# Fillers at a stage border, another order around the last chunk, and share rows in the last stage of an eight-core decoder kernel

## The diff under test

- Stage 1, last chunk: both halves of the convolution of the last chunk are done together, and the mean of the last chunk comes ahead of the residual products of the chunk before it. ScalarE and VectorE take the squares of that chunk later, inside the last body. GpSimd's angle steps are divided over two bodies.
- Border: ten fillers after the last MLP product of stage 1, and ten ahead of stage 2's first scores.
- Stage 6: the shares (8 columns per token) are turned once into rows, as a high part and a low part in rows 0 to 7 and 32 to 39; each expert's share is then spread by one wide product with a selecting column. The share of the last expert goes to a bank of `up_ps` and is copied by ScalarE; VectorE weighs the last expert straight from its PSUM bank. The twelve fillers ahead of the centring go, the total is centred without the last two experts' outputs, which are centred by themselves, and the table load of ScalarE comes ahead of the last squares.

```diff
--- before.py
+++ after.py
@@ -301,8 +301,10 @@
                     for k in (2 * n - 2, 2 * n - 1):
                         coming.split_high(pool.tensor_copy, pool, k)
                         coming.split_low(pool, k)
+                    if n == LAST - 3:
+                        path.angles(pool)
                 elif n == LAST - 2:
-                    path.angles(pool)
+                    path.wrapped_angles(pool)
                 else:
                     keys.fill(pool)
                     keys.fill_q(pool)
@@ -396,13 +398,15 @@
                 mm.then_inc(mlp_joined, 1)
 
             def body(n, earlier, later):
-                mean(n)
                 if later:
+                    mean(n)
                     project_gate(n + 1)
                 if not earlier:
                     join_mlp()
                 if later:
                     convolve(n + 1, 0)
+                    if n + 1 == LAST:
+                        convolve(n + 1, 1)
                 else:
                     path.centre_o(pe, centre, gate_ps[:, 1, W // 2:])
                     keys.project(pe, centre, (conv_ps[:, 0], conv_ps[:, 1]), gate_ps[:, 0], gate_ps[:, 1])
@@ -412,7 +416,9 @@
                 if n == 0:
                     pe.wait_ge(fc_split, 3)
                 fc(n)
-                if later:
+                if n + 1 == LAST:
+                    mean(LAST)
+                elif later:
                     convolve(n + 1, 1)
                 if n == 0:
                     pe.wait_ge(mlp_copied, 2)
@@ -421,6 +427,8 @@
                     pe.wait_ge(y_log_ready, LAST)
                     keys.project_q(pe, g, mean_ps[:], 0)
                 mlp(n)
+                if not later:
+                    keep_warm(pe, g, fc_ps[:], 10)
 
 
             pe.wait_ge(conv_loaded, 32)
@@ -450,6 +458,11 @@
                 act.wait_ge(y_log_ready, n + 1)
                 act.activation(rstd[:], rstd[:], ACT.Exp, scale=-0.5).then_inc(rstd_ready, 1)
 
+            def squares_of(n):
+                act.wait_ge(y_ready, n + 1)
+                act.activation(squares_parts[1][:], y_ps[:], ACT.Square, bias=y_bias[:, 0:1]).then_inc(squares_high, 1)
+                act.activation(squares[:], y_ps[:], ACT.Square, bias=y_bias[:, 0:1]).then_inc(squares_ready, 1)
+
             def body(n, earlier, later):
                 act.wait_ge(c_ready, n + 1)
                 act.activation(sq_parts[1][:], c[:], ACT.Square).then_inc(sq_high, 1)
@@ -457,6 +470,7 @@
                 if later:
                     gates(n + 1)
                 else:
+                    squares_of(n - 1)
                     path.sines(act)
                 load_ln_exp(nc, act)
                 if earlier:
@@ -467,11 +481,8 @@
                 act.activation(rs[:], rs[:], ACT.Exp, scale=-0.5).then_inc(rs_ready, 1)
                 act.wait_ge(scaled_ready, n + 1)
                 act.activation(s_fc[:], rs[:], ACT.Silu, bias=fc_bias[:, 0:1]).then_inc(s_ready, 1)
-                if not later:
-                    return
-                act.wait_ge(y_ready, n + 1)
-                act.activation(squares_parts[1][:], y_ps[:], ACT.Square, bias=y_bias[:, 0:1]).then_inc(squares_high, 1)
-                act.activation(squares[:], y_ps[:], ACT.Square, bias=y_bias[:, 0:1]).then_inc(squares_ready, 1)
+                if n + 1 < LAST:
+                    squares_of(n)
 
             act.wait_ge(gate_loaded, 16)
             act.copy(gate_w[1][:], w_gate).then_inc(gate_high, 1)
@@ -512,13 +523,16 @@
             def body(n, earlier, later):
                 dve.wait_ge(mean_ready, n + 1)
                 dve.tensor_tensor(c[:], h[:], mean_ps[:, None, :].to_broadcast([P, 2, W]), ALU.subtract).then_inc(c_ready, 1)
-                if earlier:
+                if earlier and later:
                     low_squares(n - 1)
                 dve.wait_ge(sq_ready, n + 1)
                 split_low(dve, sq_parts[0][:], sq[:], sq_parts[1][:]).then_inc(sq_low, 1)
                 if later:
                     hidden(n + 1, 0)
+                if n + 1 == LAST:
+                    hidden(n + 1, 1)
                 if not later:
+                    low_squares(n - 1)
                     keys.high_k(dve, conv_ps[:, 0], 0, 0)
                     keys.low_k(dve, conv_ps[:, 0], 0, 0)
                 if earlier:
@@ -930,6 +944,8 @@
                 pe.wait_ge(keys.mask_ready, 2)
             pe.wait_ge(v_copied[0], 4)
             pe.wait_ge(keys.out_copied, 2)
+            if chunk_count > 1:
+                keep_warm(pe, g, o_ps[:], 10)
             scores(0, 0, 0)
             scores(0, 1, 0)
             chunks(body)
@@ -1206,6 +1222,10 @@
             mm.then_inc(self.down_ready, 1)
 
     def down(self, pe, k):
+        self.down_high(pe, k)
+        self.down_low(pe, k)
+
+    def down_high(self, pe, k):
         self.loaded(pe, k, "down")
         self.wait(pe, self.y_ready, k - 1)
         out = self.y_ps[:, k % 2]
@@ -1213,6 +1233,9 @@
             pe.wait_ge(self.high_ready, 2 * k + m + 1)
             for part, weight in enumerate(self.weights.part("down", self.order[k], m)):
                 pe.matmul(out, weight, self.h_high[:, k % 2, m], start=(m == 0 and part == 0), stop=False)
+
+    def down_low(self, pe, k):
+        out = self.y_ps[:, k % 2]
         for m in range(2):
             pe.wait_ge(self.low_ready, 2 * k + m + 1)
             mm = pe.matmul(out, self.weights.part("down", self.order[k], m)[1], self.h_low[:, k % 2, m], start=False, stop=(m == 1))
@@ -1646,6 +1669,8 @@
     NR, NS = 8, 2
     NE = NR + NS
     TT = W // P
+    LOW_ROW = 32
+    ROWS = LOW_ROW + NR
     with ExitStack() as ctx:
         def sb(name, shape, dt=F32):
             return ctx.enter_context(nc.sbuf_tensor(tag + name, shape, dt))
@@ -1669,18 +1694,26 @@
         higher = sb("higher", [P, TT, NR, NR])
         ties = sb("ties", [P, TT, NR, NR])[:]
         rank = sb("rank", [P, TT, NR])
-        share = sb("share", [P, TT, NR])
+        share = sb("share", [P, TT, ROWS])
+        share_rows = sb("share_rows", [ROWS, W], F32R)
+        select = sb("select", [ROWS, NR], F32R)
         total = sb("total", [P, W])
 
         logits_ready, logits_copied, logits_turned = sem("logits_ready"), sem("logits_copied"), sem("logits_turned")
         v_step = sem("v_step")
         shifted, exp_ready = sem("shifted"), sem("exp_ready")
+        zeroed, selected, rows_turned, rows_high, rows_split, share_copied = (
+            sem("zeroed"), sem("selected"), sem("rows_turned"), sem("rows_high"), sem("rows_split"), sem("share_copied"))
         token_share_ready, share_ready, weighed, summed = sem("token_share_ready"), sem("share_ready"), sem("weighed"), sem("summed")
         stored = g["stored"]
         centred_sum = sem("centred_sum")
         HW = W // 2
         y_halves = (ex.gate_ps[:, 0, 0:HW], ex.gate_ps[:, 1, 0:HW])
         norm = Norm(nc, sb, sem, g, centred_sum, y_halves, (ex.up_ps[:, 0, 0:HW], ex.up_ps[:, 1, 0:HW]))
+
+        def share_bank(k):
+            return ex.up_ps[:, 0] if k == NE - 1 else shares_ps[:, k % 2]
+
         block = ctx.enter_context(nc.Block())
 
         @block.sync
@@ -1693,21 +1726,41 @@
         @block.gpsimd
         def _(pool):
             ex.split_x_low(pool)
+            pool.memset(share[:], 0.0).then_inc(zeroed, 1)
             for k in range(NE):
                 ex.low(pool, k)
 
         @block.tensor
         def _(pe):
+            def turn_shares():
+
+                pe.wait_ge(token_share_ready, 1)
+                for t in range(TT):
+                    mm = pe.transpose(shares_ps[0:ROWS, 0, t * P:(t + 1) * P], share[:, t], ident[:])
+                mm.then_inc(rows_turned, 1)
+
             def spread_share(k):
 
-                if k >= NS:
-                    if k >= NS + 2:
-                        pe.wait_ge(weighed, k - NS - 1)
-                    pe.wait_ge(token_share_ready, 1)
-                    for t in range(TT):
-                        mm = pe.matmul(shares_ps[:, k % 2, t * P:(t + 1) * P], share[:, t, order[k]:order[k] + 1].to_broadcast([P, P]), ident[:],
-                                       start=True, stop=True)
-                    mm.then_inc(share_ready, 1)
+                if k < NS:
+                    return
+                if k == NS:
+                    pe.wait_ge(selected, 1)
+                    pe.wait_ge(rows_split, 1)
+                if k == NE - 1:
+                    pe.wait_ge(ex.h_ready, 2 * NE)
+                elif k >= NS + 2:
+                    pe.wait_ge(weighed, k - NS - 1)
+                pe.matmul(share_bank(k), select[:, order[k]:order[k] + 1].to_broadcast([ROWS, P]), share_rows[:],
+                          start=True, stop=True).then_inc(share_ready, 1)
+
+            def centre_part(value, start=False, stop=False):
+
+                for half, out in enumerate(y_halves):
+                    if stop:
+                        pe.wait_ge(weighed, NR + half)
```

(93 more changed lines are left out.)

## The program it belongs to

```python
# stage 1 (L0_attn): gated convolution and MLP
p = hidden_states @ in_proj_w.T
h, gate = p[..., :I], silu(p[..., I:])
h = (causal_conv(h, conv_w) + conv_b) * gate
m = silu(_layernorm(h, ln_g, ln_b) @ fc_w.T + fc_b) @ cproj_w.T + cproj_b
out = (m + h) @ out_w.T

# stage 2 (L0_xattn): attention of x on ctx, 16 heads of 8
softmax(q @ k.T / sqrt(8)) @ v @ wo + bo

# stage 6 (L1_ffn): 8 routed and 2 shared SwiGLU experts, top 2 of the routed
scores = softmax(x @ gate_w + gate_b)
weights, indices = top_k(scores, 2)
expert(x) = (silu(x @ w1 + b1) * (x @ w2 + b2)) @ w3 + b3
out = mean(shared experts) + sum(weights * routed[indices])
```

## Where the time went without the edit

| | before |
|---|---|
| time, median of 3 runs | 658.07 us (653.96 to 659.77) |
| profiled execution, its own time | 661.12 us |
| its span on the slowest core (core 0) | 659.1 us |
| spans of the 8 cores | 644.8 to 659.1 us |
| mean granted TensorE clock, core 0 / core 3 | 0.947 / 0.969 |
| TensorE (PE) busy | 580.6 us, 88% |
| VectorE / ScalarE / GpSimd busy | 396.2 / 331.7 / 195.4 us |

### One profiled run, no edit

The page is one execution under the profiler, slowest core; times in us unless marked ns, Lnnn a source line. Parts: engine busy times, 40 slices in busy tenths (PEclk is TensorE's granted clock), DMA queues, the critical chain, the costliest instruction groups (busy, mean ns, idle before and its releaser), DMA issues. The chain is left out here.

```text
span 659.1 us, 11114 instructions; the slowest of 8 cores (644.8 to 659.1 us)
## 1 busy us (share of the span) xinstructions
PE 580.6 (88%) x4471; PEld 414.5 (63%) x4471; DVE 396.2 (60%) x708; ACT 331.7 (50%) x562; POOL 195.4 (30%) x164
## 2 busy tenths in 40 slices
PE   4899999847999999998999896888799995988996
PEld 2677777625667666676566553455488772555884
DVE  1655555578677677774278746799666622423455
ACT  3376677734667766665355427000033513555663
POOL 1345776660001000000035352022622102443552
PEclk9999999969999999999899998799867997899999
DMA  8900000002111221110000014000000000200000
GB/s 219 298 20 2 0 1 0 1 11 47 31 36 38 45 49 27 35 22 1 1 1 0 1 26 167 0 1 0 1 2 2 3 2 4 81 1 1 0 1 16
DMA packets 23090, 19.72 MB, mean 30 GB/s; under 512 B 18368, under 2 KB 20160, under 8 KB 22144
## 3 DMA queue, kind: packets, MB, share of 16 engines
q1 hardware_dynamic: 23040, 19.03, 11.2%
HBM read 15.09 MB, written 0.26 MB: 23 GB/s over the span
## 5 line engine op out<-in xcount | busy, mean ns | idle before, releaser
L835 PE MATMUL s_s_ps<-s_Kbd,s_Qbd 128*128 128x512 f32 x216 | 64.1, 435 | 19.9 <-DVE s_E L1035 10.7
L966 ACT ACTIVATE s_E<-s_E 128x1024 f32<-128x1024 f32 x36 | 38.1, 1059 | 73.6 <-DVE s_E L1035 73.6
L1033 DVE TENSOR_REDUCE s_top<-s_s_ps 128x16 f32<-128x1024 f32 x36 | 44.1, 1224 | 39.1 <-PE s_s_ps L835 24.9
L1268 POOL TENSOR_TENSOR s_h<-s_u,s_a 128x512 f32<-128x512 f32 x16 | 20.2, 1281 | 143.7 <-ACT s_u L1237 143.7
L835 PEld LDWEIGHTS s_s_ps<-s_Kbd,s_Qbd 128*128 128x128 f32 x216 | 40.9, 204 | 32.5 <-issue 20.9
L862 PEld LDWEIGHTS s_o_ps<-s_Vbd,s_PT 128*64 128x64 f32 x1152 | 36.5, 138 | 17.6 <-ACT s_PT L996 13.3
L1035 DVE TENSOR_TENSOR s_E<-s_s_ps,s_top 128x1024 f32<-128x1024 f32 x36 | 44.1, 1224 | 1.2
L862 PE MATMUL s_o_ps<-s_Vbd,s_PT 128*64 128x18 f32 x1152 | 40.1, 212 | 3.8 <-ACT s_PT L996 3.8
L2273 ACT ACTIVATE s_share<-s_E 128x128 f32<-128x128 f32 (+7 forms) x8 | 5.5, 690 | 72.7 <-DVE s_E L2401 72.7
L996 ACT COPY s_PT<-s_t_ps 128x512 f32<-128x512 f32 x72 | 38.2, 583 | 7.2 <-PE s_t_ps L849 6.9
L849 PE MATMUL s_t_ps<-ident,s_E 128*128 128x128 f32 x288 | 39.2, 279 | 0.0
(11 more groups left out here) (475 smaller groups left out, 1488.5 us busy)
## 6 DMA issues: line engine op xcount, KB each, us to landing
s_Kbd<-s_K SPq DMA_DIRECT2D x112, 32.0 KB
s_C<-in_ctxT SPq DMA_DIRECT2D x9, 256.0 KB, 2.9
others<-in_xT SPq DMA_DIRECT2D x1, 1792.0 KB, 14.4
s_raw_experts<-in_s_gate SPq DMA_DIRECT2D x1, 1280.0 KB, 8.0
s_raw_experts<-in_s_up SPq DMA_DIRECT2D x1, 1280.0 KB, 10.6
s_raw_experts<-in_s_down SPq DMA_DIRECT2D x1, 1280.0 KB, 5.9
s_w_down<-in_s_down SPq DMA_DIRECT2D x1, 1024.0 KB, 12.7
s_raw_experts<-in_s_gate SPq DMA_DIRECT2D x1, 1024.0 KB, 13.4
```

What stands on the lines that cost most here:

```text
L835: mm = pe.matmul(s_ps[:, b], Qbd[u][:, q, at], Kbd[:, u, k, at], start=(q == 0), stop=(q == k == 1 and not masked))
L966: act.activation(E[:, pr % 2], E[:, pr % 2], ACT.Exp, scale=DH ** -0.5).then_inc(exp_ready, 1)
L1033: dve.tensor_reduce(top[:, e], s, AX_X, ALU.max).then_inc(top_ready, 1)
```

## A guess before measuring

Each changed place lies on a path that sets the end, since all stages end at a barrier of all engines. 2.2 + 1.0 + 3.1 + 3.3 = 9.6 us, less waits 9, giving 649 us, range 644.5 to 654.5.

## On the chip

The kernel now needs 1.1% less time.

| | before | after |
|---|---|---|
| time, median of 6 runs | 658.91 us (653.96 to 661.36) | 651.91 us (647.15 to 658.45) |
| profiled execution, its own time | 661.12 us | 650.16 us |
| spans of the 8 cores | 644.8 to 659.1 us | 637.6 to 648.4 us |
| mean granted clock of the slowest core | 0.947 | 0.952 |

The ratio is 0.9887, 95% interval 0.984 to 0.9934: 7.4 us faster (4.3 to 10.5). It leaves out the slow run after the change, 658.45 us, in which the four cores of one half of the chip showed a lower clock than the others; the medians include it and differ by 7.0 us. The time after lies in the forecast range; it moved by less than the 9 us forecast.

A forecast was written before the change was run, and what follows sets the result against it.

The forecast's parts named there:

- The loop of the last stage: Stage 6 loop, bound by TensorE: one wide product replaces eight share passes in six rounds, 3.1 us gained.
- one wide product takes about 0.23: Stage 6 loop: one wide product takes about 0.23 us against 0.82 for eight share passes, 0.6 us per round.
- The 0.5 us charged for turning the shares once: Stage 6: turning the shares once costs about 0.5 us, taken off the loop's 3.6 us to give 3.1.
- The tail of the last stage: Stage 6 tail: twelve fillers and ScalarE's copy go, 2.2 us; table load off the path, 1.1; together 3.3 us.
- The table load: Stage 6 tail: the table load of 1.28 us moves off the path, counted as 1.1 us gained.
- The order of stage 1: Stage 1, last chunk: GpSimd's low halves of h come about 3 us earlier for the mean; 1.0 us gained.
- the charge of about 2 us for what now lies in between: Stage 1: mean ahead of chunk 6's residuals, its squares between on ScalarE; 1.0 us taken of about 3 us earlier.
- The border: Border of stages 1 and 2: fillers keep the clock up for the first two groups of scores, 2.2 us gained.
- most of 2 x 1.45 us counts: Border: VectorE waits for both first score groups, so most of their 2 x 1.45 us saving counts, taken as 2.2.
- The way to the other side: Slowest core: fillers and denser products bring further lower-clock stretches, about 662 us; slower by over 1% given 0.03.

## Afterwards

### Why the prediction was right in the whole and off in three of its terms

The main cause of the measured 7.4 us is the last stage: its part of the change alone, put into the kernel before, brought the stage from 65.2 to 61.1 us on all eight cores and the kernel to a ratio of 0.9927. The other order of stage 1 gives 2.3 us in stage 1, and stage 2, with the fillers at the border and the effect of the new order on it, another 0.9. The forecast was 9 us, in terms of 3.1 + 3.3 for the last stage, 1.0 for stage 1 and 2.2 for the border, less a little. Three of four terms were mis-sized: two came out 2.0 and 1.3 us smaller, one 1.3 us larger, and that the time came this near the forecast is in that part luck.

- **The loop of the last stage (forecast 3.1 us, measured 1.1).** Here each expert's share is spread over the partitions by one wide product in place of eight passes. The step that failed is "one wide product takes about 0.23" us: with what it holds up around it, it cost 0.4 us more, and a round fell from 5.03 to 4.76 us only. The 0.5 us charged for turning the shares once held: 6 x 0.27 - 0.5 = 1.1. The wide product has 40 rows among neighbours of 128, and its weight load started after 0.36 us of idle time of the weight loader, in every round and on all eight cores, the next one after 0.24. With the same product on 128 rows, the rest zeros, a round took 4.35 us and the loop 3.5 us less than before: the forecast's size, and nothing but the row count differs. Where two such products of 40 rows follow one another, at the end of the loop, the second load has no idle time before it. The Trainium skill, "TensorE: Matmul & The Clock Gate", section "Architectural detail: the array is 16× 32×32, not 1× 128×128", says that TensorE's queue can take weight loads ahead of products in flight; in this stage the trace agrees where both tiles have 128 rows or both have 40, and not between 40 and 128. The same page, section "Step-by-step: what each phase is for", says that a load's time goes by columns, not rows; the trace agrees: 0.18 us for 40 rows, 0.19 for 128. What was lost is the overlap, not a longer load.
- **The tail of the last stage (forecast 3.3, measured 3.0).** The size is right, its split is not shown. The forecast was 2.2 us for the twelve fillers in front of the centring (1.5) and ScalarE's copy of the last expert (0.7), and the way from the last hidden product to the first residual fell from 8.56 to 6.42 us, 2.1. But in the kernel before the total was summed at 649.99 us and the centring behind the fillers began at 650.72, so the fillers alone held it up for 0.7 us at most, an estimate from these two rows. The rest would then come from the copy and from the new order of the centring, which takes the total without the last two experts and was given no term; no run took the three apart. The table load was forecast at 1.1 us and measured 0.87: put back behind the squares it brought the end part from 6.00 to 6.87 us. It costs less than its 1.28 us since ScalarE, with the table loaded, waits 0.36 us for the variance.
- **The order of stage 1 (forecast 1.0, measured 2.3).** The mechanism held: the last chunk's mean came 3.6 us earlier (3 in the forecast), since the second half of its convolution and GpSimd's low parts did. The step that failed is the charge of about 2 us for what now lies in between. Putting the mean ahead of chunk 6's residual products costs the path nothing, because VectorE subtracts the mean while those products run; only the two squares of chunk 6 on ScalarE count, 1.3 us. 3.6 - 1.3 = 2.3. This split is read from the timelines; no run has the squares alone. With the old order alone put back, stage 1 lost the 2.3 us again on all cores.
- **The border (forecast 2.2, measured 0.9).** The fillers, products of no use to the result, keep the clock up for the first scores of stage 2, two groups of six products of 2.90 us each at the lower clock. The step that failed is "most of 2 x 1.45 us counts". VectorE, which takes the scores, was busy with its spreads of K beside both groups and waited only 0.81 us for each. The first group gives 0.9 us. At the second group, two things limit it. VectorE has two more spreads to do, so the group's reduction can't start before 9.34 us of the stage, against 11.14 in the kernel before (the median; 10.45 in another execution with the same stages 1 and 2); with fillers in TensorE's rest between the groups too, it started there on all eight cores. And the clock, kept at 1.00 over the border by the fillers, falls to 0.50 after TensorE has rested behind the first scores, on one core after a rest of 3.0 us and just when the second group runs (2.76 us for it there), which leaves 1.0 of the possible 1.8 us, by these medians. A third thing was in no term: the new order of stage 1 takes 0.5 us back in stage 2. By the start of the last score reduction the fillers brought 1.35 us with the old order (166.40 to 165.05 us) and 1.4 with the new one (166.93 to 165.55); 1.4 - 0.5 = 0.9. These are medians over cores that differ by 0.8 us and more, of one execution each. How the order does it stays open: without fillers the lower clock lasted 17 us on four of the eight cores with the new order, 10 us at most in the kernel before; but in the kernel with only the last stage changed, whose stages 1 and 2 are those of before, one core had 17 us as well.
- **The way to the other side (the lower clock spreading on the slowest core, 662 us)** did not come. The cores differ as before in how long they run at the lower clock (24 to 55 us between 300 and 560 us of the span, 27 to 53 before); why some cores have longer stretches there than others was not tried.

### What to carry to other kernels

A small product that replaces many passes should have the tile of its neighbours: 40 rows among products of 128 cost 0.4 us each time, and padding with zeros took it away. When one engine works beside a slow product and then waits for it, a faster product saves about that wait and not its own whole saving: here 0.81 us of wait against 1.45. And where the span's slowest core differs from run to run, read a change between two landmarks of its own part on all cores: where the clock is steady, tenths of a microsecond are seen there, while the ratio of whole runs leaves 3 us open either way.

### What the hardware showed that was not expected

- In the last stage's rounds a weight load of 40 rows behind products of 128 began only after the loader had been idle for 0.36 us, and the load of 128 rows behind the 40-row product after 0.24 us; between tiles of 128 rows, and between two of 40, the loader had no such stretch there. The 0.36 us are the same in every round on all eight cores. Another row count is not the only thing that does this: in stage 1 the loads for the projection of the keys, all of 128 rows, have idle stretches of 0.24 us as well. The cause inside the engine stays open.
- The twenty fillers that kept the clock at 1.00 over the border moved its fall to 6.4 to 12.8 us into the stage; before, it was at 0.50 within 2 us. They also made the stretch shorter, 3.4 us on six of the eight cores against 10.2 us on five before. Filling TensorE's next rest too moved the fall later still, to 12 to 28 us, and on two cores it did not come within the first 165 us; by the 32nd reduction that was worth no clear gain (165.43 against 165.55 us).
